# Two-layer kernel on one core: the cell's part of the read-out accumulated by TensorE, and the first attention sequence prepared between the read-out's chunks

## The edit

The cell's part is no longer added by VectorE: TensorE adds it into the same PSUM bank behind the rows' products, for chunks 0 and 1 as a product of C itself, for the others from a high and a low part of CU through the identity. ScalarE then takes the tanh straight from that bank into BUF. The turned results go to banks of PT, the first sequence's rows to a part of PS.

The loops over the chunks are unrolled. The first four tiles get their variance and power after chunk 0, and the normalisation, turning, splitting, queries, keys, positions and values of sequence 0, and the rows of sequence 1, stand between later chunks in each engine's program. GpSimd zeroes the group buffers one by one as soon as the read-out has passed over them, and sets their rows of ones itself in place of eight DMAs. The power of tiles 4 to 7 comes after the last group buffer, and that of tiles 8 to 31 after GpSimd's whole part of sequence 0; VectorE waits for it before sequence 1.

```diff
@@ -241,6 +241,10 @@
         VPB = [VP[:, p * 1024:(p + 1) * 1024].rearrange("p (t h c) -> p t h c", t=2, c=32) for p in range(2)]
...
         PAB = [PA, PB]
+        PSE = PS[:, 1024:1280]
+        TURNED = [PT[:, 512 + p * 512:1024 + p * 512] for p in range(2)]
+        OUTH = [BUF[:, p * 512:(p + 1) * 512] for p in range(2)]
+        CUP, CUH, CUL = PS[:, 0:256], PRY[:, 0:256], PRY[:, 256:512]
         OH = [OHS[:, p * 256:(p + 1) * 256] for p in range(2)]
...
@@ -248,6 +252,10 @@
         CST = [COLS[:, n * B:(n + 1) * B] for n in range(3)]
         XV = X[:, :].rearrange("p (t d) -> p t d", d=D)
+        def x_bank(b):
+
+            return PSE if begins(b) else PAS
+
         def o_bank(b):
...
@@ -255,7 +263,7 @@
         GATE = [[bank[:, k * 512:(k + 1) * 512] for k in range(3)] for bank in (PS, PT)]
         SG = [VP[:, k * 256:(k + 1) * 256] for k in range(3)]
-        C, IG, CU = (VP[:, k * 256:(k + 1) * 256] for k in (3, 4, 5))
+        C, IG = (VP[:, k * 256:(k + 1) * 256] for k in (3, 4))
         CWT = VP[:, 1024:1280]
...
@@ -328,18 +336,14 @@
                 sp.wait_ge(qk_hi, 2 * b + 2)
...
                 for gr in range(GROUPS):
-                    if not begins(b):
+                    if begins(b):
+                        sp.wait_ge(k_set, 5 * (gr + 1))
+                    else:
                         sp.wait_ge(st_mm, GROUPS * (b - 1) + gr + 1)
...
                                      HL[par][32 * gr + 8 * j:32 * gr + 8 * j + 8, :].bitcast(F32)).then_inc(km[gr], 16)
-
-            sp.wait_ge(zeroed, 5)
-            for j in range(4):
-                sp.dma_start(YLO[32 * j:32 * j + 1, 0:3840].bitcast(F32).rearrange("p (g n c) -> p g n c", g=3, n=5)[:, :, j, :],
-                             ONES[0:3, :]).then_inc(k_ones, 16)
-                sp.dma_start(KM[3][32 * j:32 * j + 1, j * 256:(j + 1) * 256].bitcast(F32), ONES[0:1, :]).then_inc(k_ones, 16)
             spread(0, 0)
...
@@ -432,21 +436,26 @@
             pool.wait_ge(gu_split, 1)
             g.tensor_tensor(GUS[1], GUS[2], GUS[0], ALU.subtract).then_inc(gu_split, 1)
-            pool.wait_ge(ro_mm, CHUNKS)
-            for gr in range(GROUPS):
-                g.memset(KQ[gr].bitcast(F32), 0.0).then_inc(zeroed, 1)
-            g.memset(M2.bitcast(F32), 0.0).then_inc(zeroed, 1)
-            pool.wait_ge(zeroed, 5)
-            pool.wait_ge(ro_add, CHUNKS)
-            g.memset(VP[:, :], 0.0).then_inc(zeroed, 1)
-            pool.wait_ge(zeroed, 6)
-            for p in range(2):
-                g.memset(VPB[p][:, :, :, HD:HD + 1], 1.0).then_inc(zeroed, 1)
-
-            pool.wait_ge(t_var, 1)
-            g.tensor_scalar(RS[:, :], MV[:, TILES:], EPS, None, ALU.add).then_inc(t_rs, 1)
-            pool.wait_ge(t_rs, 1)
-            for cols in (slice(0, 4), slice(4, TILES)):
+            g.memset(M2.bitcast(F32), 0.0).then_inc(m_zero, 1)
+
+            def clear_values():
+                g.memset(VP[:, :], 0.0).then_inc(v_set, 1)
+                pool.wait_ge(v_set, 1)
+                for p in range(2):
+                    g.memset(VPB[p][:, :, :, HD:HD + 1], 1.0).then_inc(v_set, 1)
+
+            def clear_keys(gr, chunks):
+                pool.wait_ge(ro_mm, chunks)
+                g.memset(KQ[gr].bitcast(F32), 0.0).then_inc(k_set, 1)
+                pool.wait_ge(k_set, 5 * gr + 1)
+                for j in range(4):
+                    g.memset(KM[gr][32 * j:32 * j + 1, j * 256:(j + 1) * 256].bitcast(F32), 1.0).then_inc(k_set, 1)
+                pool.wait_ge(k_set, 5 * (gr + 1))
+
+            def rstd_tiles(k, variances, cols):
+                pool.wait_ge(t_var, variances)
+                g.tensor_scalar(RS[:, cols], MV[:, TILES:][:, cols], EPS, None, ALU.add).then_inc(t_rs, 1)
+                pool.wait_ge(t_rs, k + 1)
                 g.tensor_tensor(RS[:, cols], RS[:, cols], EPST[:, cols], ALU.pow).then_inc(t_rstd, 1)
...
@@ -511,8 +520,17 @@
                     if last and gr > 0:
                         down_rest(gr + 3)
+            pool.wait_ge(ro_mm, 2)
+            clear_values()
+            rstd_tiles(0, 1, slice(0, 4))
+            clear_keys(0, 3)
+            clear_keys(1, 5)
             low_parts(0, 0)
+            clear_keys(2, 8)
+            clear_keys(3, 8)
+            rstd_tiles(1, 2, slice(4, 8))
             sequence(0, 0, False)
+            rstd_tiles(2, 2, slice(8, TILES))
             pool.wait_ge(ld_bias, 16)
...
@@ -610,27 +628,24 @@
             s.activation(GLANCE[:, :], VEC[:, 4:5], ACT.Sigmoid)
...
                 scan_pair(p, p % 2, turned=p < CHUNKS - 1)
-            act.wait_ge(cu_mm, 1)
-            s.activation(CU, PB[:, 0:256], ACT.Copy).then_inc(cu_cp, 1)
-            with act.Fori(0, CHUNKS // 2) as k:
-
-                for p in range(2):
-                    act.wait_ge(ro_add, 2 * k + p + 1)
-                    h = ROT[:, p * 512:(p + 1) * 512]
-                    s.activation(h, h, ACT.Tanh, bias=VEC[:, 3:4]).then_inc(ro_tanh, 1)
-
+
+            def tanh_out(i):
+                act.wait_ge(ro_mm, i + 1)
+                if i >= 2:
+                    act.wait_ge(ro_tr, i - 1)
+                s.activation(OUTH[i % 2], PAB[i % 2][:, :], ACT.Tanh, bias=VEC[:, 3:4]).then_inc(ro_tanh, 1)
             def split_sequence(b):
...
                     act.wait_ge(qk_mm, b)
-                s.activation(TH, PAS, ACT.Copy).then_inc(t_hi, 1)
+                s.activation(TH, x_bank(b), ACT.Copy).then_inc(t_hi, 1)
             def values(b, par):
...
                 s.activation(VPB[par][:, :, :, 0:HD],
-                             PAS.rearrange("p (t h d) -> p t h d", t=2, d=HD), ACT.Copy).then_inc(v_cp, 1)
+                             x_bank(b).rearrange("p (t h d) -> p t h d", t=2, d=HD), ACT.Copy).then_inc(v_cp, 1)
             def high_parts(b, par):
...
@@ -706,10 +721,18 @@
                 act.wait_ge(g_mm, c)
                 s.activation(TURN, PA[:, :], ACT.Exp, scale=-1.0).then_inc(g_exp, 1)
-            act.wait_ge(zeroed, 8)
+            tanh_out(0)
+            act.wait_ge(cu_mm, 1)
+            s.activation(CUH, CUP, ACT.Copy).then_inc(cu_hi, 1)
+            for i in range(1, 5):
+                tanh_out(i)
             split_sequence(0)
+            tanh_out(5)
             high_parts(0, 0)
+            tanh_out(6)
+            act.wait_ge(v_set, 3)
             values(0, 0)
+            tanh_out(7)
             split_sequence(1)
...
@@ -878,50 +900,44 @@
             scan_pair(CHUNKS - 1, 1, more=False)
-            pe.wait_ge(cell, 3 * B + 1)
-            mm(PB[:, 0:256], w(UO), C, start=True, stop=True).then_inc(cu_mm, 1)
-
-            def read_out(i, p):
-                if isinstance(i, int) and i < 2:
-                    pe.wait_ge(cu_cp, 1)
-                else:
-                    pe.wait_ge(ro_add, i - 1)
+            def read_rows(i):
+                if i >= 2:
+                    pe.wait_ge(ro_tanh, i - 1)
                 cols = ncols(i, CHUNK)
-                three(PAB[p][:, :], wh(WO), wl(WO), YHI[:, cols], YLO[:, cols], start=True, stop=True).then_inc(ro_mm, 1)
-
-            def turn_out(i, p):
+                three(PAB[i % 2][:, :], wh(WO), wl(WO), YHI[:, cols], YLO[:, cols], start=True)
+
+            def read_cell(i):
+                out = PAB[i % 2][:, :].rearrange("p (b s) -> p b s", b=2)
+                if i < 2:
+                    mm(out, w(UO), C.unsqueeze(1).broadcast_to([P, 2, S]), start=False, stop=True,
+                       skip_group_check=True).then_inc(ro_mm, 1)
+                    return
+                pe.wait_ge(cu_lo, 1)
+                mm(out, IDR[:, :], CUH.unsqueeze(1).broadcast_to([P, 2, S]), start=False, stop=False, skip_group_check=True)
+                mm(out, IDR[:, :], CUL.unsqueeze(1).broadcast_to([P, 2, S]), start=False, stop=True,
+                   skip_group_check=True).then_inc(ro_mm, 1)
+
+            def turn_out(i):
                 pe.wait_ge(ro_tanh, i + 1)
-                if not (isinstance(i, int) and i < 2):
+                if i >= 2:
                     pe.wait_ge(ro_x, i - 1)
                 for t in range(4):
-                    ins = nc.tensor.transpose(PS[:, p * 512 + t * 128:p * 512 + (t + 1) * 128],
-                                              ROT[:, p * 512 + t * 128:p * 512 + (t + 1) * 128], ident)
+                    ins = nc.tensor.transpose(TURNED[i % 2][:, t * 128:(t + 1) * 128],
+                                              OUTH[i % 2][:, t * 128:(t + 1) * 128], ident)
                 ins.then_inc(ro_tr, 1)
-
-            read_out(0, 0)
-            read_out(1, 1)
-            turn_out(0, 0)
-            read_out(2, 0)
-            turn_out(1, 1)
-            with pe.Fori(1, CHUNKS // 2 - 1) as k:
-                read_out(2 * k + 1, 1)
-                turn_out(2 * k, 0)
-                read_out(2 * k + 2, 0)
-                turn_out(2 * k + 1, 1)
-            read_out(CHUNKS - 1, 1)
-            turn_out(CHUNKS - 2, 0)
-            turn_out(CHUNKS - 1, 1)
```

(115 more changed lines are left out.)

## The program it belongs to

```python
# x: 16 sequences x 256 positions x 128 features, float32
x = x + L0_attn(layernorm(x))   # softmax over a single head: every position adds the same value row
x = x + L0_ffn(layernorm(x))    # recurrent cell, below
x = x + L1_attn(layernorm(x))   # 16 heads of 8, causal
x = x + L1_ffn(layernorm(x))    # 64 experts, 8 chosen, and a shared one

def L0_ffn(x):                  # x is (T=16, B=256, 128)
    c, _ = lax.scan(step, c0, x)            # 16 steps with gates f, i, g
    return jnp.tanh(jnp.einsum('tbi,oi->tbo', x, wo) + c_final @ uo.T + bo)

def L1_attn(x):
    q = split_heads(x @ Wq) + pos           # pos: cosine encoding, 256 x 8
    k = split_heads(x @ Wk) + pos
    v = split_heads(x @ Wv)
    s = where(causal_mask, -max, q @ k.T * 128**-0.5)
    return merge_heads(softmax(s) @ v) @ Wo
```

## Baseline

| | us |
|---|---|
| median of 3 runs | 965.16 (964.96 to 966.05) |
| profiled execution, its own time | 965.35 |
| its span | 963.6 |
| PE busy in the span | 897.6 |
| DVE busy in the span | 783.0 |
| POOL busy in the span | 564.0 |
| ACT busy in the span | 530.3 |

### Profiler output for the unedited kernel

The page is one execution under the profiler, slowest core; times in us unless marked ns, Lnnn a source line. Parts: engine busy times, 40 slices in busy tenths (PEclk is TensorE's granted clock), DMA queues, the critical chain, the costliest instruction groups (busy, mean ns, idle before and its releaser), DMA issues.

```text
span 963.6 us, 19830 instructions
## 1 busy us (share of the span) xinstructions
PE 897.6 (93%) x5339; PEld 701.0 (73%) x5339; DVE 783.0 (81%) x1754; ACT 530.3 (55%) x878; POOL 564.0 (59%) x649
## 2 busy tenths in 40 slices
PE   3787389999999999999999999999999999999998
PEld 2565267777777677787887887887887887878886
DVE  4886578888988998789789889788888888888664
ACT  0344246565556556765565565665565555656554
POOL 6120535555555556767657657666666667657665
PEclk9999689999999999999999999999999999999999
DMA  9100033333333333234433433433433434434431
GB/s 348 72 0 1 6 57 50 50 48 50 46 48 47 47 50 70 85 121 125 136 114 117 147 107 119 147 109 120 146 110 121 141 106 127 140 98 136 142 128 59
DMA packets 65743, 93.76 MB, mean 97 GB/s; under 512 B 11228, under 2 KB 30824, under 8 KB 65416
## 3 DMA queue, kind: packets, MB, share of 16 engines
q1 hardware_dynamic: 65672, 93.00, 34.9%
HBM read 77.15 MB, written 3.15 MB: 83 GB/s over the span
## 4 chain that ended last, share of the span: by engine, by line
PE 71%; DVE 13%; issue 5%; POOL 5%; ACT 3%; DMA 1%; DVEq 1%; SPq 1%; POOLq 0%; ACTq 0%
PE PS L807 5%; PE PS L808 5%; PE PS L809 5%; PE PT L807 5%; PE PT L809 5%; PE PT L808 5%; PE PB L1195 4%; PE PB L1198 4%; PE PB L1196 4%; PE PS L972 4%; PE PB L1010 3%; PE PT L995 3%; DVE BUF L1726 3%; PE PT L997 2%; PE PB L1024 1%
## 5 line engine op out<-in xcount | busy, mean ns | idle before, releaser
L1726 DVE TENSOR_TENSOR BUF<-PS,CWB 128x512 f32<-128x512 f32 x256 | 175.3, 685 | 78.3 <-ACT PS L740 70.7
L740 ACT ACTIVATE PS<-PS 128x512 f32<-128x512 f32 x256 | 149.0, 582 | 103.2 <-PE PS L809 102.1
L1422 DVE TENSOR_REDUCE MX<-PS 128x2 f32<-128x512 f32 (+1 forms) x192 | 129.8, 685 | 17.0 <-PE PS L974 8.6
L1734 DVE TENSOR_TENSOR BUF<-BUF,PT 128x512 f32<-128x512 f32 x192 | 132.0, 687 | 9.8
L534 POOL TENSOR_TENSOR WL<-BUF,WH 128x512 fp32r<-128x512 f32 x64 | 83.0, 1298 | 62.9 <-ACT WH L750 62.7
L807 PE MATMUL PS<-YHI,GUH 128*128 (+1 forms) x264 | 104.0, 394 | 6.9 <-DVE BUF L1734 6.9
L534 POOL TENSOR_TENSOR PRX<-BUF,PRX 128x512 fp32r<-128x512 f32 x64 | 83.0, 1298 | 45.6 <-ACT PRX L750 45.4
L534 POOL TENSOR_TENSOR HID<-VP,HID 128x512 fp32r<-128x512 f32 x64 | 82.9, 1296 | 42.2 <-ACT HID L750 41.4
L656 ACT ACTIVATE BUF<-PT 128x1536 f32<-128x1536 f32 x64 | 93.0, 1453 | 26.6 <-PE PT L997 26.2
L534 POOL TENSOR_TENSOR PRY<-BUF,PRY 128x512 fp32r<-128x512 f32 x64 | 83.1, 1299 | 40.8 <-ACT PRY L750 40.8
L808 PE MATMUL PS<-YLO,GUH 128*128 (+1 forms) x264 | 103.5, 392 | 0.0
(11 more groups left out here) (346 smaller groups left out, 2263.5 us busy)
## 6 DMA issues: line engine op xcount, KB each, us to landing
CWB<-CWD SPq DMA_DIRECT2D x512, 128.0 KB, 2.8
YLO<-HL SPq DMA_DIRECT2D x96, 48.0 KB
YLO<-YHI SPq DMA_DIRECT2D x96, 48.0 KB
GUW<-gu SPq DMA_DIRECT2D x1, 4224.0 KB, 16.2
WD<-wd SPq DMA_DIRECT2D x1, 2112.0 KB, 21.9
X<-x SPq DMA_DIRECT2D x4, 512.0 KB, 5.7
out<-X SPq DMA_DIRECT2D x8, 256.0 KB, 2.8
YHI<-HL SPq DMA_DIRECT2D x32, 48.0 KB
```

The lines of the kernel that those rows point to most:

```text
L740: s.activation(EG[u % 3], EG[u % 3], ACT.Silu).then_inc(e_silu, 1)
L1422: v.tensor_reduce(MX[:, col:col + 512 // k], PS[:, bank * 512:(bank + 1) * 512].rearrange("p (j k) -> p j k", k=k), AX.X, ALU.max).then_in ...
L1726: v.tensor_tensor(SIL[u % 2], EG[u % 3], CW[u % SLOTS], ALU.mult).then_inc(e_act, 1)
L1734: v.tensor_tensor(PRF[u % 4], SIL[u % 2], EU[u % 3], ALU.mult).then_inc(e_prod, 1)
```

## Expected

Latency, not an engine's throughput, was taken to bound the kernel where the change acts. 965.2 less 14.3 for the early start plus 6.7 for the wait gave 957.6 us, range 953.0 to 961.5.

## Timing with the edit

The edit hardly moved the run time (-0.37%).

| | before | after |
|---|---|---|
| median of 9 runs | 965.43 us (964.96 to 966.05) | 962.24 us (960.82 to 962.95) |
| profiled execution, its own time | 965.35 us | 960.82 us |
| its span | 963.6 us | 959.1 us |
| DVE busy | 783.0 us | 779.4 us |
| PE busy | 897.6 us | 901.4 us |

The ratio of the times is 0.9963, with a 95% interval from 0.9953 to 0.9974: faster by 0.37%. The profiled execution is the fastest of the nine. The executions with a granted clock of 0.991 or 0.992 took 960.82 to 961.82 us, those with 0.988 or 0.989 took 962.24 to 962.95.

A forecast was written before the change was run, and what follows sets the result against it.

The forecast's parts named there:

- The early start: From the scan's end to the first score: shorter read-out path, positions 13.3 us earlier plus 1 us, gain about 14.3 us.
- The positions: Positions added to sequence 0's first queries and keys: forecast at 100.9 us instead of 114.23, 13.3 us earlier.
- the waits on the turning and splitting: Before the first positions: an estimated 1.9 us of waits in VectorE's new program.
- the first turned chunk: After the scan's end: some 3.5 us were allowed before the first turned chunk arrives.
- less work at the slow clock: Added to the 13.3 us of the earlier positions: 1 us for less slow-clock work.
- a small part of the 38 us: From the scan's last cell update to the first score product, TensorE was said to work in only a small part.
- the first score product: End of the path before sequence 0's scores: taken to start at 125.14 us in the kernel before.
- The way from the positions to the true first product: Positions to first score: forecast as 10.9 us that stays, with the other four chunks fitting beside it.
- The wait for the power: Start of sequence 1: VectorE waits for tiles 8 to 31's power behind GpSimd's last mask; nearly all 6.7 us reach the end.
- second wait: Earlier-power experiment's rival: another wait of about the same length hides behind VectorE's; time within 2 us of 962.2, no chance given.
- The experts: Experts' loop after the attention: the prediction's sum has no term for it, neither gain nor loss.

## Review

### Why the prediction was wrong in size

The change made the kernel faster, as forecast, but by 3.2 us (965.43 to 962.24, ratio 0.9963 with an interval from 0.9953 to 0.9974) where 7.6 were forecast, and 962.24 lies above the range that ended at 961.5. The main cause of the measured outcome is a gain that was mostly given back. The first attention sequence started 16.1 us earlier. Then 8.2 us were lost in a wait for a power of 24 columns (tiles 8 to 31) that the change had put behind GpSimd's work on that sequence, and 3.5 us in the experts' loop, where the forecast had nothing. For the profiled execution 965.35 - 16.1 + 8.2 + 3.5 = 960.95, and it took 960.82.

**The early start (forecast 14.3 us, measured 16.1).** The mechanism held: VectorE paces what is left of the read-out, and only four chunks stand ahead of the first positions. The positions were forecast at 100.9 us and came at 98.83, 15.4 us earlier than before: the waits on the turning and splitting, taken as 1.9 us, came to 0.36, and the first turned chunk arrived 2.9 us after the scan instead of 3.5. For less work at the slow clock the forecast added 1 us; it was 0.7 in this execution (16.1 less 15.4) and nothing in the three other traced runs with the same read-out (15.0, 15.2 and 15.4 less 15.2, 15.3 and 15.4). With the preparation of the first sequence put back behind the read-out, the lead was 7.3 us and the kernel took 969.84 us; so 8.9 of the 16.1 us come from preparing the sequence between the chunks and 7.3 from the shorter read-out and the smaller variance and power.

**Two readings, without harm.** TensorE was said to work in a small part of the 38 us around the read-out; it was busy for 18.5 of them, at a mean granted clock of 0.74. The prediction took a product at 125.14 us for the first score product. That one started at 122.31, as the timeline shows; the chain of waits had cut off what lay beside it. The way from the positions to the true first product was 8.1 us before and after, so that the misreading fell out of the difference.

**The wait for the power (forecast 6.7 us, measured 8.2).** The place and the mechanism were forecast: the power of 24 columns took 4.2 us behind the last mask of sequence 0, and VectorE idled 7.14 us. It began sequence 1 at 133.34 us, where with the lead of 16.1 it would have begun at 126.4, so 7.0 us late. The remaining 1.2 us fit what was left out, the clock: TensorE idled 6.16 us behind VectorE, and the granted clock was 0.63 to 0.69 in the ten microseconds from 130. From 134.42 to 138.70 us TensorE took 4.28 us for a run of products which at full clock, in the kernel before, took 2.32. No run separated this from the wait. With the power moved ahead of sequence 0, into time in which GpSimd was idle, and nothing else changed, the wait was 0.17 us, the clock stayed, and the kernel took 953.62 us, 8.6 less. This settles that the place of the power, and no second wait behind it, was the cause.

**The experts (forecast nothing, measured 3.5 us lost).** This is the step of the sum that failed. The prediction carried the lead unchanged to the end, because the change does not touch the experts' instructions. Less these 3.5 us the time would be about 958.7 (an estimate from 962.24), inside the range. But it changes what stands ahead of them: in the kernel before, 937 instructions of VectorE, its waits included, stand ahead of its loop over the chunks, in the changed one 933. Each trip took 71.56 to 71.87 us instead of 71.07 to 71.12. Two small copies that nothing reads, added to VectorE's program in an idle stretch long before that loop (935 instead of 933), brought the experts from 578.6 to 576.1 us and the kernel to 959.58; beside the earlier power they did the same again (953.62 to 951.21, or 0.9874 to 0.9845 of the kernel before). Two unread copies taken out of the kernel before (935 instead of 937) took its experts from 575.1 to 576.1 us. So the loss hangs on where VectorE's loop lies and not on what it does: at 935 the experts took 576.1 to 576.2 us in three kernels, whichever programs the other engines had, and at 933 they took 578.3 to 578.6 us in three.

How it reaches the end can be read from the traces. TensorE executes the same 2509 products behind the last exponential in all of these kernels, so that their starts can be compared one by one. In the changed kernel TensorE loses 2.0 of the 3.5 us within 3 us of VectorE's start behind the jump, in steps of 0.26 to 0.51 us per trip, behind a stretch in which VectorE stood idle for 3.4 to 3.6 us instead of 2.1 to 2.4; most of the rest is lost in the other part of each trip. With the loop behind 935 instructions, VectorE's stretch was 3.2 to 3.5 us, and TensorE lost 0.9 to 1.1 us behind it and next to nothing elsewhere.

What happens in that stretch is shown in part only. VectorE stops at 537.25 us with the last addition of a chunk and starts at 540.82 with the first product of the next trip, and the profile names nothing that it waits for. Two packets of the instruction queue, of 8 KB each, start in between, at 537.27 and 538.55 us. In the kernel before the first of the two starts 1.0 us before VectorE stops (at 543.08, the stop at 544.11), the second at 544.06. In all 35 trips of the seven traces two such packets start between 1.1 us before VectorE's stop and its next start, and VectorE starts 2.1 to 2.5 us behind the second (2.15 us here before the change, 2.27 after it). So most of the longer stretch goes with the later packets. The Trainium skill, in "Runtime: NRT & Kernel Launch", section "Instruction fetch mechanics", says that a taken branch whose target is outside the fetched window makes the engine wait for a fetch. These rows agree with that, though they do not say to which engine the packets go. Why two or four instructions should move the packets, and why in the changed kernel time is also lost in the other part of each trip (a later idle stretch of VectorE is 3.25 us long instead of 3.03), stays open.

**The median.** The profiled execution is 1.4 us below the median of the nine. The five executions of 962.24 us and more had a granted clock of 0.988 or 0.989, the four faster ones 0.991 or 0.992, so the sum above is that of a good draw. It fits that nearly the same code gave a lead of 16.1 us at the first sequence in one traced run and of 15.0, 15.2 and 15.4 in three others, where the clock came back at another moment. No run isolated this.

### What to carry to other kernels

Work that is moved off the critical path needs its own deadline checked: here a power of 24 columns, 4.2 us on an engine that is idle 40% of the time, cost 8.6 us because it stood behind the last mask of a sequence and not in front of the first. When TensorE stops for some microseconds, allow for slow products afterwards (about 1.2 us here, by difference, for a stop of 6.2 us). And before a lead is carried through a long loop that the change doesn't touch, allow some tenths of a microsecond per trip for code that has moved: compare the period of the loop before and after, count the instructions ahead of it with the waits included, and try a shift by two instructions before looking for another cause.

### What the runs showed of the hardware beyond what was expected

- The time of a loop whose instructions are the same changes with its place in VectorE's program: trips of 71.1 us became 71.1 to 71.4 with two instructions fewer ahead of it and 71.5 to 71.9 with four fewer, in all 1.0 and 3.2 to 3.5 us.
- VectorE idled 2.1 to 3.6 us at each jump back in this loop of 117 instructions, waits not counted; in most trips the profile names nothing that it waited for. In each of the 35 trips traced, two packets of the instruction queue start ahead of it, the second 2.1 to 2.5 us before VectorE goes on.
- GpSimd's power took 1.04 us for 4 columns of 128 and 4.2 us for 24, that is 0.16 us for each further column. In three parts (4, 4 and 24 columns) the power took 6.28 us, in two (4 and 28) 5.81.
- TensorE's adding of a broadcast 128 x 256 part into a bank, as two products of 512 columns, took 0.46 us of TensorE per chunk in place of 0.69 us of VectorE, which paces the read-out: with the preparation of the first sequence kept behind it, a chunk took 1.5 us instead of 2.0 to 2.2.
